# Odd slots: one square on ScalarE, the rounded square made by VectorE from SBUF

**Trace summary.** The page is one execution under the profiler, slowest core; times in us unless marked ns, Lnnn a source line. Parts: engine busy times, 40 slices in busy tenths (PEclk is TensorE's granted clock), DMA queues, the critical chain, the costliest instruction groups (busy, mean ns, idle before and its releaser), DMA issues.

```text
span 304.6 us, 3685 instructions
## 1 busy us (share of the span) xinstructions
PE 220.3 (72%) x1284; PEld 181.7 (60%) x1284; DVE 146.0 (48%) x262; ACT 137.4 (45%) x257; POOL 157.7 (52%) x162
## 2 busy tenths in 40 slices
PE   0003006999900878899978988997988999999995
PEld 0002004766600746578866866886966778889894
DVE  7005761483503356753555557446366653447302
ACT  1000003798900275666747544766655466731000
POOL 6777777777777777777777777771000000000000
PEclk9999655599975699999999999999999999999999
DMA  8920000017000000045000001500000034000000
GB/s 264 352 79 15 7 8 7 5 23 156 16 7 7 6 6 7 9 125 61 7 7 9 7 8 56 130 9 2 0 0 3 0 119 56 0 0 2 2 0 0
DMA packets 16575, 11.99 MB, mean 39 GB/s; under 512 B 11859, under 2 KB 15251, under 8 KB 16430
## 3 DMA queue, kind: packets, MB, share of 16 engines
q1 hardware_dynamic: 11154, 9.92, 11.7%
q0 software_dynamic: 4992, 1.29, 4.0%
q10 hardware_dynamic: 412, 0.56, 0.6%
HBM read 9.13 MB, written 2.62 MB: 39 GB/s over the span
## 4 chain that ended last, share of the span: by engine, by line
PE 48%; POOL 23%; DVE 13%; issue 10%; ACT 4%; DMA 1%; DVEq 0%; ACTq 0%
POOL emb L240 23%; PE ybank L555 7%; DVE sq_lo L373 5%; PE xbank L546 4%; PE acc L514 4%; PE acc L515 4%; PE ring L501 4%; PE acc L517 4%; PE ring L479 3%; DVE gs L387 3%; PE acc L555 3%; PE xbank L525 2%; PE xbank L548 2%; PE xbank L547 2%; PE ybank L574 2%
## 5 line engine op out<-in xcount | busy, mean ns | idle before, releaser
L240 POOL DMA_INDIRECT emb<-in_tbl,idx x156 | 156.5, 1003 | 48.6 <-issue 47.2
L373 DVE TENSOR_TENSOR sq_lo<-squares,sq_hi 128x512 fp32r<-128x512 f32 x96 | 65.6, 689 | 48.8 <-ACT sq_hi L267 33.0
L264 ACT ACTIVATE squares<-ring 128x512 f32<-128x512 f32 x96 | 58.5, 609 | 56.6 <-PE ring L501 56.3
L267 ACT ACTIVATE sq_hi<-ring 128x512 fp32r<-128x512 f32 x96 | 58.2, 606 | 0.0
L256 ACT CAST xt<-ring 88x512 fp32r<-88x512 f32 (+1 forms) x32 | 18.1, 581 | 74.5 <-PE ring L479 74.1
L501 PE MATMUL ring<-xt,sel 88*128 88x512 f32 (+1 forms) x96 | 43.8, 460 | 2.5 <-ACT xt L256 1.5
L546 PE MATMUL xbank<-xdiag,xkt_hi 128*128 128x320 f32 x52 | 19.8, 381 | 30.5 <-DVE gs L387 28.5
L514 PE MATMUL acc<-sq_hi,w_hi 128*128 128x512 f32 x96 | 41.1, 428 | 0.0
L387 DVE COPY gs<-xbank 128x320 f32<-128x320 f32 x52 | 25.4, 488 | 31.3 <-PE xbank L548 31.3
L517 PE MATMUL acc<-sq_lo,w_hi 128*128 128x512 f32 x96 | 39.0, 407 | 0.0
L515 PE MATMUL acc<-sq_hi,w_lo 128*128 128x512 f32 x96 | 38.6, 402 | 0.0
(11 more groups left out here) (90 smaller groups left out, 246.7 us busy)
## 6 DMA issues: line engine op xcount, KB each, us to landing
spill<-gparts SPq DMA_DIRECT2D x4, 640.0 KB, 3.0
xdiag<-spill SPq DMA_DIRECT2D x32, 80.0 KB
w_sb<-in_w SPq DMA_DIRECT2D x1, 2496.0 KB, 16.4
emb<-in_tbl,idx POOLq DMA_INDIRECT x156, 2.3
wt_sb<-in_wt SPq DMA_DIRECT2D x2, 512.0 KB, 13.5
gs<-in_w_pairs SPq DMA_DIRECT2D x2, 448.0 KB, 6.8
gs<-in_sel ACTq DMA_DIRECT2D x1, 366.0 KB
gs<-in_inc ACTq DMA_DIRECT2D x1, 117.0 KB
```

The source lines that it names most:

```text
L240: pool.indirect_dma_start(out=emb[:, t, f * D:(f + 1) * D], out_offset=None, in_=tables[f], in_offset=bass.IndirectOffsetOnAxis(ap=idx[:, ...
L264: nc.scalar.activation(squares[:, g % NP, :], ring[:, q % RING, :], ACT.Square).then_inc(squared, 1)
L267: nc.scalar.activation(sq_hi[:, g % NS, :], ring[:, q % RING, :], ACT.Square).then_inc(ring_read, 1)
L373: nc.vector.tensor_tensor(sq_lo[:, g % NS, :], squares[:, g % NP, :], sq_hi[:, g % NS, :].bitcast(F32), ALU.subtract).then_inc(lo_ready, 1)
```

**Old kernel.**

| | before |
|---|---|
| median of 3 runs | 305.96 us (305.72 to 307.38) |
| profiled execution, its own time | 306.44 us |
| its span in the profile | 304.6 us |
| PE busy | 220.3 us (72%) |
| DVE busy | 146.0 us (48%) |
| ACT busy | 137.4 us (45%) |
| POOL busy | 157.7 us (52%) |

**Task.**

```python
e = jnp.stack([tbl_0[ids[:, 0]], ..., tbl_38[ids[:, 38]]], axis=1)   # (512, 39, 16)
# two layers, m = 39: W0 (39*39 -> 128), W1 (39*128 -> 128)
for W in (W0, W1):
    Wr = W.reshape(m, xk.shape[1], 128)
    xk = jnp.einsum('bid,bjd,ijh->bhd', e, xk, Wr)
    outs.append(xk)
z = jnp.sum(jnp.concatenate(outs, axis=1), axis=-1)                  # (512, 256)
h = jnp.concatenate([z, dense_ctx], axis=1)
h = jnp.maximum(h @ W_top1 + b_top1, 0.0)
h = jnp.maximum(h @ W_top2 + b_top2, 0.0)
y = h @ W_top3
```

**Change tried.** On odd slots ScalarE squares the ring once, to `squares`, and releases the ring entry. VectorE then casts `squares` to `sq_hi`, waits for that, and subtracts as before; TensorE waits for the cast where it waited for ScalarE. Even slots keep both squares on ScalarE. The semaphore `squared` is gone; VectorE waits for `ring_read` alone.

```diff
+def hi_on_act(g):
+    return g % 2 == 0
...
 def square(g):
...
-                nc.scalar.activation(squares[:, g % NP, :], ring[:, q % RING, :], ACT.Square).then_inc(squared, 1)
+                if not hi_on_act(g):
+                    nc.scalar.activation(squares[:, g % NP, :], ring[:, q % RING, :], ACT.Square).then_inc(ring_read, 1)
+                    return
+                nc.scalar.activation(squares[:, g % NP, :], ring[:, q % RING, :], ACT.Square)
                 if g >= NS:
                     act.wait_ge(chunk_used, g + 1 - NS)
                 nc.scalar.activation(sq_hi[:, g % NS, :], ring[:, q % RING, :], ACT.Square).then_inc(ring_read, 1)
...
             def low(g):
-                dve.wait_ge(squared, g + 1)
                 dve.wait_ge(ring_read, entry_of(g) + 1)
                 if g >= NS:
                     dve.wait_ge(chunk_used, g + 1 - NS)
+                if not hi_on_act(g):
+                    nc.vector.tensor_copy(sq_hi[:, g % NS, :], squares[:, g % NP, :]).then_inc(hi_by_dve, 1)
+                    dve.wait_ge(hi_by_dve, g // 2 + 1)
                 nc.vector.tensor_tensor(sq_lo[:, g % NS, :], squares[:, g % NP, :],
                                         sq_hi[:, g % NS, :].bitcast(F32), ALU.subtract).then_inc(lo_ready, 1)
...
             def layer1(g):
...
-                pe.wait_ge(ring_read, entry_of(g) + 1)
+                if hi_on_act(g):
+                    pe.wait_ge(ring_read, entry_of(g) + 1)
+                else:
+                    pe.wait_ge(hi_by_dve, g // 2 + 1)
```

More of the change, by code:

```diff
@@ L162, in build @@
         ring_read = sem("ring_read")
-        squared = sem("squared")
+        hi_by_dve = sem("hi_by_dve")
         lo_ready = sem("lo_ready")
```

**Estimate beforehand.** The prediction took TensorE, waiting in turn for VectorE at the copies of G, as the bound. Casts costing 6.5 us and 0.5 us, less about 1 us given back, made 306.0 + 6.0 = 312.0 us, range 307.8 to 315.5.

**Outcome.** Slower: a run takes 0.88% more time than it did.

The kernel after took 309.25 us (median of 6 runs, 308.82 to 309.95), against 306.24 us for the kernel before, measured again with it. The ratio is 1.0088, with a 95% interval of 1.0059 to 1.0117: slower by 3.0 us by the medians, clear of the noise but 0.9% only, where +6.0 us was forecast.

What follows compares the result with a forecast made beforehand.

Steps and rivals of the forecast that it cites:

- TensorE bounds the middle of the kernel: Middle of the kernel: TensorE is the bound and, at the copies of G, waits for VectorE, 18 waits, 11.8 us.
- A cast takes 0.5 us, 24 us in all: VectorE, odd slots: 0.5 us per 512-element cast, estimated from 802 ns for 896 elements; 24 us of VectorE time.
- The casts cost 0.65 us in each of ten blocks and 0.5 us in the other three together: Main loop's thirteen blocks: 6.5 us over ten outside the z2-filled slots, 0.5 us together in three where TensorE is full.
- both prices: Two odd lows per block: 0.4 us before the first copy of G, 0.25 us before the third; 0.65 us together.
- ScalarE had held VectorE's pair of subtractions there for 0.1 us: Before the first copy: ScalarE held it about 0.1 us longer than VectorE itself, slack subtracted from the 0.5 us cast.
- ScalarE's earlier releases of the ring give back about 1 us: Ring entries: ScalarE releases them earlier, giving back about 1 us; TensorE was said hardly to wait for ScalarE.
- The sum: Whole kernel: cast costs less the ring's give-back, +6.0 us, taking 306.0 us to 312.0 us.
- The stated way to the other side: Odd slots: 0.6 us less ScalarE work moves copies of G forward, a third of 11.8 us goes, 302 us; faster 0.08.

**Why the prediction was off.**

The main cause of the measured +3.0 us (306.24 us to 309.25 us): 48 casts of 451 ns each were put on VectorE, and 26 of them stand in its queue in front of a copy of G that TensorE waits for. With the casts added alone, and ScalarE left with both squares, the kernel took 313.75 us against 306.91 us, +6.8 us. The change gives a large part of that back, because ScalarE's second square had itself been holding VectorE: with that square gone from the odd slots and no cast in its place (their rounded squares left out) the kernel took 302.30 us, -4.6 us.

- TensorE bounds the middle of the kernel, and where the copies of G run it waits for VectorE. It held for the copies. With the casts only in the 26 slots between copies the kernel took 311.15 us (+4.2 us), with them only in the other 22 slots 305.56 us (-1.35 us). In those 22 slots the freed square more than pays for the cast.
- A cast takes 0.5 us, 24 us in all. The size was nearly right: 451 ns in the mean, 21.6 us. The Trainium skill, in "VectorE: DVE Perf Modes", section "The perf-mode tier table (the rule you actually need)", puts an fp32 copy from SBUF to SBUF at twice the rate of a `tensor_tensor`. The traces agree in direction, but the whole instruction is not half as long: the cast's median was 420 ns, where the subtraction of as many elements took 689 ns in the mean before.
- The casts cost 0.65 us in each of ten blocks and 0.5 us in the other three together, 7.0 us. The total came near, +6.8 us, but by luck in part, for the single prices did not hold and one stretch at a lower clock may be in it. A stretch here is the time from the transpose of one block to that of the next, in the profiled executions. With the casts added alone the stretches of blocks 1, 2, 5, 6, 8, 9, 10 and 12 grew by 0.1 to 0.6 us. Those of blocks 3, 7 and 11 grew by 0.9 to 1.1 us, as VectorE goes there almost without a pause. Block 2, from which both prices had been read, grew by 0.33 us and not by 0.65 us. The prediction took it that ScalarE had held VectorE's pair of subtractions there for 0.1 us. It was more: the cast moved the first copy by only 0.22 us, and from the first copy to the third it added 0.12 us where 0.25 us was forecast. In slots filled with z2 products block 8 lost 0.45 us and block 12 only 0.12 us, so full slots did not always hide a cast: in block 8 the five steps of the next tile's split stand on VectorE before the first copy, in block 12 they do not.
- ScalarE's earlier releases of the ring give back about 1 us, as TensorE hardly waits for ScalarE. This is the step that failed: the term was 4.6 us. It was read from TensorE's waits alone. Those name the last link, the copy of G on VectorE. One link further back, VectorE's own waits in the kernel before named ScalarE for 18.3 us before xkt_lo and 16.5 us before the subtractions. So ScalarE was on the path, through VectorE. With ScalarE's second square gone from the odd slots and no cast in its place, seven of the twelve stretches were 0.4 us shorter or more. In ten of the twelve blocks ScalarE came 0.48 us sooner to xkt_hi, which had stood behind that square, and in five of them (1, 4, 5, 8 and 9) the first copy of G followed by 0.42 to 0.55 us; in block 9 xkt_hi came 2.54 us after its transpose before, and 2.06 us with the square gone. In blocks 7 and 11 the first copy gave 0.17 us, and 0.3 us came from TensorE's wait for ScalarE's copy of a turned part.
- The sum was 7.0 - 1.0 = +6.0 us. With the measured terms it is 6.8 - 4.6 = +2.2 us, against +3.0 us; the 95% intervals of the two terms, worked out from their ratios times 306.9 us, are +5.6 to +9.4 us and -5.8 to -2.6 us and wide enough for the difference. The whole change was timed apart from its parts, against 306.24 us and not 306.91 us.
- The stated way to the other side, that ScalarE's second square really holds the subtractions, that VectorE takes the casts in its idle time, and that the kernel goes to 302 us, was half of the truth. The first half is what the relief gives by itself, 302.30 us; that the number is the same is chance. What failed is the second half: before the copies of G the casts do not fit into VectorE's idle time.

VectorE's own waits, 97 us to the end (total us, times, longest us), show the missed link. Before:

```profile
DVE xkt_lo L378 <- ACT xkt_hi L279: 18.3, 14, 1.6
DVE sq_lo L373 <- ACT sq_hi L267: 16.5, 15, 1.6
```

After:

```profile
DVE xkt_lo L387 <- ACT xkt_hi L286: 13.7, 14, 1.4
DVE sq_lo L382 <- ACT sq_hi L274: 10.9, 11, 1.5
...
DVE sq_hi L380 <- ACT squares L269: 5.8, 9, 0.9
```

VectorE waits 10.2 us less for ScalarE's xkt_hi and second square (34.8 to 24.6 us), and 5.8 us of new waiting for the single square stand in front of the casts. The totals name the link but do not price it: with the square gone and no cast, VectorE waited 38.6 us for ScalarE (13.7 for xkt_hi, 20.0 for the second square of even slots, 4.9 for the single one), more than before, in a kernel that took 4.6 us less.

**What to carry over.**

A list of waits names one link. Before calling an engine idle and its relief worthless, follow the chain back: who does the engine that is named last wait for? Then price the relief by what the next thing in the chain does with it, not by the sum of the waits. And price work that is moved to a half idle engine by its place in that engine's queue: the same cast, together with the square that it freed, changed the time by -1.35 us in 22 slots and by +4.2 us in 26 others. A change that moves work is two changes; measure the cost and the relief apart.

**What the runs showed of the hardware.**

While GpSimd issued gathers, the same cast of 128x512 from SBUF to SBUF took now 0.42 us, now up to 0.65 us (kernel after, 32 casts from 61 to 206 us, 408 to 647 ns); after the last gather all 14 took 409 to 427 ns. The traces of the four kernels with casts tie the long ones to the gathers. Of 101 casts during the gathers 22 took more than 0.48 us, and each of the 22 ended 0.25 us after the end of a gather's record (246 to 253 ns). No cast of the 101 ended between 0.11 us before the end of a gather's record and 0.24 us after it. After the last gather none of 43 took more than 0.43 us. So a cast that would have ended just there was held until 0.25 us after the gather. In block 6 of the kernel after, that came out as 0.27 us of the kernel's time.

The Trainium skill says in "SBUF — State Buffer", section "Who interferes with whom", that VectorE in a mode with two ports and GpSimd lock each other out of a shared pair of ports, and that the later one waits. The trace agrees with a wait of VectorE of up to 0.23 us, but not with one for the whole of a gather: 45 casts that lay wholly inside the record of one gather (most records last 0.94 to 0.95 us) took 0.41 to 0.44 us. That the ports are the cause was not isolated.

With the casts added alone, TensorE's mean grant was 0.79 from 157 to 165 us, right behind a stretch with 5.05 of 7.00 us busy, and 1.00 in the stretches around.
